# Errands of a node pass: neighbours by shifts over partitions, rows turned by DVE, scans in pieces

### What is the reference?

```python
h = relu(layernorm(x)); x = x + gat(h, edge_index, edge_attr_64)            # 8 heads, softmax over incoming edges
h = relu(layernorm(x)); x = x + rgcn_block(h, src, dst, edge_type, edge_weight)
h = relu(layernorm(x)); x = x + rgcn_bases(edge_index, edge_type, h)        # two inner layers, mean per (relation, dst)
h = relu(layernorm(x)); x = x + sage(h, edge_index)                         # mean over segments of dst = src ids
# rgcn_bases: agg = segment_sum(x[src], rel * N + dst) / max(cnt[rel, dst], 1)
# sage:       mean = segment_sum(x[nbr], dst) / max(cnt[dst], 1); x @ W1.T + b1 + mean @ W2.T + b2
```

### What was edited?

Pieces of the errands are re-timed and their means replaced. The previous and next keys (`prev`, `nxt`) come by four shifted SBUF transfers instead of a round trip through DRAM; edge-ordered rows are turned on DVE (32 x 32 blocks) and go to DRAM in runs of 32 elements; the scans over 5120 columns go in pieces of 1024, one to a step; the second-order records are loaded after a gap of 18 steps (`SP_GAP`). The scatters go five to a step from step -2 instead of four from step 0; the errands of SP start at step 8 and those of DVE at step 9 instead of 11 and 11.

```diff
+    def turned_blocks(row, buf):
+        for b in range(2):
+            n = min(32, ET - 32 * b)
+            for j in range(4):
+                yield (row[b * 32 * P:(b * 32 + n) * P].rearrange("(t q) -> t q", q=P)
+                       [:, 32 * j:32 * (j + 1)], buf[32 * j:32 * j + n, 32 * b:32 * (b + 1)])
+    CH, SP_GAP = 1024, 18
     def errands_sp(sp):
 ...
             sp.dma_start(rec3, rec_d.rearrange("(t q) c -> q t c", q=P)).then_inc(loaded[j], 16)
             yield
             sp.wait_ge(cols[j], 1)
-            sp.dma_start(row_d[0:1, 0:1], ends[0:1, 0:1]).then_inc(wrote[j], 16)
-            sp.dma_start(row_d[0:1, EP + 1:EP + 2], ends[0:1, 1:2]).then_inc(wrote[j], 16)
-            sp.dma_start(by_edge(row_d[0, 1:EP + 1]), col[:, 1:ET + 1],
-                         allow_slow_non_contiguous=True).then_inc(wrote[j], 16)
+            sp.dma_start(prev[1:P, :], col[0:P - 1, 1:ET + 1]).then_inc(back[j], 16)
+            sp.dma_start(prev[0:1, 1:ET], col[P - 1:P, 1:ET]).then_inc(back[j], 16)
+            sp.dma_start(nxt[0:P - 1, :], col[1:P, 1:ET + 1]).then_inc(back[j], 16)
+            sp.dma_start(nxt[P - 1:P, 0:ET - 1], col[0:1, 2:ET + 1]).then_inc(back[j], 16)
+            yield
             if j == 0:
-                sp.dma_start(by_edge(m.row_d[1, 0:EP]), m.relc[:, :],
-                             allow_slow_non_contiguous=True).then_inc(wrote[0], 16)
+                sp.wait_ge(rel_out, 1)
+                for to, frm in turned_blocks(m.row_d[1, 0:EP], relT):
+                    sp.dma_start(to, frm).then_inc(rel_wrote, 16)
 ...
+                yield
+            sp.wait_ge(flags[j], 1)
+            for to, frm in turned_blocks(row, keepT):
+                sp.dma_start(to, frm).then_inc(kept[j], 16)
             yield
-            sp.wait_ge(wrote[j], 80 if j == 0 else 48)
-            sp.dma_start(prev, by_edge(row_d[0, 0:EP]), ...).then_inc(back[j], 16)
-            sp.dma_start(nxt, by_edge(row_d[0, 2:EP + 2]), ...).then_inc(back[j], 16)
-            yield
-            sp.wait_ge(flags[j], 1)
-            sp.dma_start(by_edge(row_d[2 - j, 0:EP]), keep, ...).then_inc(kept[j], 16)
-            yield
-            sp.wait_ge(kept[j], 16)
+            sp.wait_ge(kept[j], 128)
             if j == 0:
 ...
-                for _ in range(10):
+                for _ in range(SP_GAP):
                     yield
         sp.wait_ge(counted_all, 1)
         sp.dma_start(kp, m.row2_d[1:2, 0:EP]).then_inc(kp_in, 16)
 ...
     def errands_pool(pool):
 ...
-                if k % 4 == 3:
+                if k % 5 == 4:
                     yield
 ...
     def errands_dve(dve):
 ...
         dve.sem_inc(cols[0], 1)
         yield
-        yield
-        flag(0, m.dstc, m.posidx)
-        yield
+        link(dve.transpose(relT, rel))
+        dve.sem_inc(rel_out, 1)
 ...
+        flag(0, m.dstc, m.posidx)
+        yield
         yield
 ...
-        link(dve.tensor_scalar(sA[0:R, :], sL[0:R, :], m.part[0:R, :], None, ALU.is_equal))
+        for z in range(2):
+            w = slice(z * EP // 2, (z + 1) * EP // 2)
+            link(dve.tensor_scalar(sA[0:R, w], sL[0:R, w], m.part[0:R, :], None, ALU.is_equal))
+            yield
+        for a in range(0, EP, CH):
+            link(dve.tensor_tensor_scan(sF[0:R, a:a + CH], sK[0:R, a:a + CH], sA[0:R, a:a + CH],
+                                        sF[0:R, a - 1:a] if a else 0.0, ALU.mult, ALU.add))
+            yield
+        for a in range(EP, 0, -CH):
+            w = slice(a - 1, a - CH - 1 if a > CH else None, -1)
+            link(dve.tensor_tensor_scan(sA[0:R, w], keep_next[:, w], sF[0:R, w],
+                                        sA[0:R, a:a + 1] if a < EP else 0.0, ALU.mult, ALU.max))
+            yield
+        link(dve.transpose(sF[0:32, 0:EP // 2], sA[0:32, 0:EP // 2]))
         yield
-        link(dve.tensor_tensor_scan(sF[0:R, :], sK[0:R, :], sA[0:R, :], 0.0, ALU.mult, ALU.add))
+        link(dve.transpose(sF[0:32, EP // 2:EP], sA[0:32, EP // 2:EP]))
         yield
-        link(dve.tensor_tensor_scan(sA[0:R, ::-1], keep_next[:, ::-1], sF[0:R, ::-1], 0.0, ...))
-        yield
-        to_edge_major(dve, link, sA, sF, cnt)
 ...
         dve.sem_inc(counted_all, 1)
-        yield
 ...
-                if b % 2:
-                    yield
             dve.tensor_tensor(to4, to4, bc(sel, NB), ALU.mult)
+            yield
 ...
-        yield
         dve.wait_ge(loaded[1], 16)
         link(dve.tensor_copy(m.srcc[:, 1:ET + 1], srec32[:, :, 0]))
         dve.sem_inc(cols[1], 1)
         yield
-        yield
         flag(1, m.srcc, m.to_node)
         yield
         yield
-        yield
         dve.wait_ge(kp_in, 16)
-        link(dve.tensor_tensor_scan(running, kp, ...[1, EP], 0.0, ALU.mult, ALU.add))
+        for a in range(0, EP, CH):
+            link(dve.tensor_tensor_scan(running[:, a:a + CH], kp[:, a:a + CH], ...[1, CH],
+                                        running[:, a - 1:a] if a else 0.0, ALU.mult, ALU.add))
+            if a + CH < EP:
+                yield
 ...
-    SP_AT, POOL_AT, DVE_AT = 11, 0, 11
+    SP_AT, POOL_AT, DVE_AT = 8, -2, 9
```

More of the change, by code:

```diff
@@ L613, in nodes @@
     yrow = [cuth(GD) for _ in range(2)]
-    prev, nxt, keep, last, lastc, far, sel, valid, spot, cntc = (cuth(ET) for _ in range(10))
+    prev, nxt, last, lastc, far, sel, valid, spot = (cuth(ET) for _ in range(8))
+    keep, rel, keepT, relT = (cuth(64) for _ in range(4))
     cnt, oh, mixes, ends = cuth(ET * R), cuth(ET * R), cuth(ET * R), cuth(4)
@@ L655, in nodes @@
     dve_own, side_own = sem("n_dve"), sem("n_side")
[L656 to L661, removed]
+    moved, loaded, cols, back, flags, kept = ([sem(f"n_{k}{j}", 0) for j in range(2)] for k in
+                                              ("moved", "loaded", "cols", "back", "flags", "kept"))
+    cleared, rel_out, rel_wrote, keeps, rel_in, counted_all, kp_in, run_out, run_wrote, run_in = (
+        sem(f"n_{k}", 0) for k in ("cleared", "rel_out", "rel_wrote", "keeps", "rels", "counted", "kp",
+                                   "run_out", "run_wrote", "run_in"))
     def ln(v, g):
@@ L679, in by8 @@
         return ap.rearrange("p (t r) -> p t r", r=R)
-    def by_edge(row):
-        return row.rearrange("(t q) -> q t", q=P)
+    def turned_blocks(row, buf):
[5 more added lines that the diff above has]
+    CH, SP_GAP = 1024, 18
     def errands_sp(sp):
-        for j, (rec_d, rec3, row_d, col) in enumerate(
-                ((m.rec_d, srec3, m.row_d, m.dstc), (m.rec2_d, srec32, m.row2_d, m.srcc))):
+        for j, (rec_d, rec3, row, col) in enumerate(
+                ((m.rec_d, srec3, m.row_d[2, 0:EP], m.dstc), (m.rec2_d, srec32, m.row2_d[1, 0:EP],
+                                                              m.srcc))):
@@ L687, in errands_sp @@
             sp.wait_ge(moved[j], ET * 16)
+            sp.wait_ge(cleared, 1)
             sp.dma_start(rec3, rec_d.rearrange("(t q) c -> q t c", q=P)).then_inc(loaded[j], 16)
             yield
-            sp.wait_ge(cleared, 1)
             sp.wait_ge(cols[j], 1)
-            sp.dma_start(row_d[0:1, 0:1], ends[0:1, 0:1]).then_inc(wrote[j], 16)
-            sp.dma_start(row_d[0:1, EP + 1:EP + 2], ends[0:1, 1:2]).then_inc(wrote[j], 16)
-            sp.dma_start(by_edge(row_d[0, 1:EP + 1]), col[:, 1:ET + 1],
-                         allow_slow_non_contiguous=True).then_inc(wrote[j], 16)
@@ L696, in errands_sp @@
-            if j == 0:
-                sp.dma_start(m.row_d[2:3, EP:EP + 1], ends[0:1, 2:3]).then_inc(wrote[0], 16)
-                sp.dma_start(by_edge(m.row_d[1, 0:EP]), m.relc[:, :],
-                             allow_slow_non_contiguous=True).then_inc(wrote[0], 16)
-            yield
-            sp.wait_ge(wrote[j], 80 if j == 0 else 48)
[L702 to L705, removed]
@@ L706, in errands_sp @@
-            yield
-            sp.wait_ge(flags[j], 1)
-            sp.dma_start(by_edge(row_d[2 - j, 0:EP]), keep,
-                         allow_slow_non_contiguous=True).then_inc(kept[j], 16)
-            yield
-            sp.wait_ge(kept[j], 16)
+            sp.dma_start(prev[1:P, :], col[0:P - 1, 1:ET + 1]).then_inc(back[j], 16)
+            sp.dma_start(prev[0:1, 1:ET], col[P - 1:P, 1:ET]).then_inc(back[j], 16)
+            sp.dma_start(nxt[0:P - 1, :], col[1:P, 1:ET + 1]).then_inc(back[j], 16)
@@ new lines, in errands_sp @@
+            sp.dma_start(nxt[P - 1:P, 0:ET - 1], col[0:1, 2:ET + 1]).then_inc(back[j], 16)
+            yield
+            if j == 0:
+                sp.wait_ge(rel_out, 1)
+                for to, frm in turned_blocks(m.row_d[1, 0:EP], relT):
+                    sp.dma_start(to, frm).then_inc(rel_wrote, 16)
+                sp.dma_start(m.row_d[2:3, EP:EP + 1], ends[0:1, 2:3]).then_inc(rel_wrote, 16)
+                yield
+            sp.wait_ge(flags[j], 1)
+            for to, frm in turned_blocks(row, keepT):
+                sp.dma_start(to, frm).then_inc(kept[j], 16)
@@ L712, in errands_sp @@
+            yield
```

(66 more changed lines are left out.)

### Where does the old version spend its time?

One profiled execution on the slowest core, in us unless ns is written; L12 is line 12 of the kernel. 1 busy time (PEld: TensorE's weight loads), 2 busy tenths in 40 slices (PEclk: granted clock), 3 DMA queues, 4 the chain that ended last, 5 costly groups with the idle time before them and its releaser, 6 DMA issues. The chain is left out here.

```text
span 2339.6 us, 24656 instructions
## 1 busy us (share of the span) xinstructions
PE 1713.0 (73%) x7424; PEld 1183.1 (51%) x7424; DVE 1469.7 (63%) x3860; ACT 767.6 (33%) x1349; POOL 825.0 (35%) x632
## 2 busy tenths in 40 slices
PE   3662689874878999899255459999699969994333
PEld 2452566653656777677133245665355535553223
DVE  4894677764888877775388847564266627874222
ACT  0011556643545766565022134443111101111000
POOL 0001555542544333332755251200631042322776
PEclk9995899997989999999555579999899979997667
DMA  4003334478723489442444131111421121111322
GB/s 116 0 0 95 131 143 160 155 88 111 155 108 143 169 145 185 147 160 117 124 138 138 60 117 63 63 37 37 131 76 54 45 81 53 61 50 41 127 88 76
DMA packets 145696, 233.36 MB, mean 100 GB/s; under 512 B 77451, under 2 KB 103060, under 8 KB 139669
## 3 DMA queue, kind: packets, MB, share of 16 engines
q1 hardware_dynamic: 123180, 175.48, 26.6%
q0 software_dynamic: 22400, 56.46, 8.3%
HBM read 92.23 MB, written 142.04 MB: 100 GB/s over the span
## 5 line engine op out<-in xcount | busy, mean ns | idle before, releaser
L1930 PE MATMUL PS<-xs,big 128*128 128x512 f32 x640 | 286.0, 601 | 0.0
L888 POOL TENSOR_TENSOR xs<-xs,bias_b 128x1024 f32<-128x1024 f32 (+1 forms) x40 | 92.7, 2317 | 441.3 <-ACT xs L451 441.3
L1047 PE MATMUL PS<-w,hT 128*128 128x272 f32 x632 | 170.0, 415 | 47.2 <-DVEq L928 34.8
L496 PE MATMUL PS<-hT,wr 128*128 128x512 f32 (+1 forms) x400 | 189.5, 619 | 18.7 <-ACT hT L982 16.5
L1930 PEld LDWEIGHTS PS<-xs,big 128*128 128x128 f32 x640 | 120.9, 194 | 138.1 <-issue 138.1
L469 PE MATMUL PS<-ident,big 128*128 128x128 f32 x400 | 65.8, 319 | 162.3 <-DMA big<-H_d,srec 114.3
L487 PE MATMUL PS<-wr,h 128*128 128x256 f32 x628 | 145.6, 385 | 22.3 <-ACT h L1003 22.1
L1047 PEld LDWEIGHTS PS<-w,hT 128*128 128x128 f32 x632 | 124.0, 202 | 73.2 <-DVEq L928 36.0
L1059 PE MATMUL PS<-w1t,h 128*128 128x256 f32 x628 | 157.9, 398 | 0.6 <-ACT h L982 0.6
L469 PEld LDWEIGHTS PS<-ident,big 128*128 128x128 f32 x400 | 55.3, 165 | 177.5 <-DMA big<-H_d,srec 118.3
L487 PEld LDWEIGHTS PS<-wr,h 128*128 128x128 f32 x628 | 116.6, 191 | 45.1 <-issue 30.8
(11 more groups left out here) (265 smaller groups left out, 3624.2 us busy)
## 6 DMA issues: line engine op xcount, KB each, us to landing
xt_d<-xh SPq DMA_DIRECT2D x39, 1056.0 KB
xs<-in_x SPq DMA_DIRECT2D x39, 512.0 KB, 4.3
hn_d<-xh SPq DMA_DIRECT2D x39, 512.0 KB, 2.6
yn_d<-xh SPq DMA_DIRECT2D x39, 512.0 KB, 3.0
out<-xs SPq DMA_DIRECT2D x39, 512.0 KB, 2.9
hn_d<-big SPq DMA_DIRECT2D x10, 512.0 KB, 4.8
hn_d<-h SPq DMA_DIRECT2D x10, 512.0 KB, 3.8
rt_d<-big SPq DMA_DIRECT2D x10, 512.0 KB, 2.7
```

Of the source, the lines that this page charges most:

```text
L496: last = pe.matmul(ps[:, f * 512:f * 512 + n * P], w[:, c * D + f * P:c * D + (f + 1) * P], hT[:, c * 512:c * 512 + n * P], start=(c == 0) ...
L888: pool.tensor_tensor(out, x, row.unsqueeze(1).to_broadcast([P, n, D]), ALU.add)\
L1047: last = pe.matmul(ps[:, i * 512:i * 512 + WX], hT0[:, c * 512 + t * P:c * 512 + (t + 1) * P], m.w0[:, c * WX:(c + 1) * WX], start=(c == 0 ...
L1930: last = pe.matmul(ps[:, z * 512:(z + 1) * 512], rT[g % 2][:, c * 512 + t * P:c * 512 + (t + 1) * P], wb[:, c * NB * D + z * 512:c * NB * ...
```

### How fast was the old version?

| what | value |
| --- | --- |
| time, median of 3 (lowest to highest) | 2330.6 us (2328.48 to 2332.87) |
| the profiled execution: its time, its span | 2341.32 us, 2339.6 us |
| busy share of the span: PE, DVE, POOL, ACT | 73%, 63%, 35%, 33% |
| mean granted TensorE clock | 0.869 |
| row addition of DVE (L943), one to a step: first, 39th | starts at 234.70 us, 1073.42 us |
| POOL in the step of 401.20 us | four scatters (L737) from 400.04 us, then additions (L888) of 2.35 us at 405.82 and 408.13 us |

### What did the forecast say?

Node-pass steps, with errands in DVE's in-order list, were taken to bound the gain: 704.5 + 25 + 24 + 11 = 764 us instead of 838.7, some 74 less; rounded down a little for slips, 2259 us, range 2236 to 2290.

### What happened to the run time?

Change in run time: -3.8%.

| | before | after |
| --- | --- | --- |
| time, median (lowest to highest) | 2331.73 us (2328.48 to 2336.82) | 2245.07 us (2243.55 to 2246.11) |
| ratio, 95% interval | | 0.9623 (0.9605 to 0.9641) |
| profiled span | 2339.6 us | 2242.8 us |
| first and 39th row addition | 234.70, 1073.42 us | 233.66, 975.57 us |
| the 38 steps between them | 838.7 us | 741.9 us |

The medians differ by 86.7 us, the two profiled executions by 96.8, because the profiled execution of before lay about 10 us above its median. Nearly all of it is in the node pass: what lies behind the 39th row addition, from 1073 us before and from 976 us after, lasts 1266 and 1267 us.

What follows compares the result with a forecast made beforehand.

Steps and rivals of the forecast that it cites:

- 38 steps of 18.54 us: Node pass, first to 39th row addition: 704.5 us if all steps last 18.54, against 838.7 before; at most 134 us returns.
- scatters: POOL, node pass: about 14 full steps instead of 20; 42 us at 3.0 each, taken as 25 for the fifth scatter's shift.
- three meetings of SP and DVE: Node pass, second half: second-order records, shifted neighbours, running-sum row; each repeats the 9.80 us situation, about 24 us together.
- two errands of 5 us, fuller start: Node pass: two errands of some 5 us and the fuller start add about 11 us together.
- wait of 30.41 us: DVE, node pass: wait for neighbours sent through DRAM one element at a time; removed by issuing loads a step or two ahead.
- a piece of about 2.2 us: DVE, node pass: three scans of 10.81 us become pieces of about 2.2 us, small enough for a step's slack.
- the wait of 9.80 us: Node pass: wait for the records, 9.80 us, removed because the load is issued a step or two ahead.
- The rival: Node pass: late short-run transfers, three meetings and two hand-overs at 30.41 us each, scatters 42; near 2404 us; chance of slower 0.03.

### Why was the prediction right, and which term was off?

The forecast was 2259 us in a range of 2236 to 2290; the kernel took 2245.07, 86.7 us less than before (ratio 0.9623, 0.9605 to 0.9641). It counted 38 steps of the node pass, each from one row addition of DVE to the next, at 18.54 us, the length of a late step whose errands cost nothing visible, and added what the scatters and the new waits would cost. The frame held: all of the gain is in the node pass, where the 38 steps fell from 838.7 to 741.9 us in the profiles, and the barrier passes it on to the end. A meeting, in the table, is a step in which DVE waits for a transfer that SP issues only in that step; the two errands of 5 us are those of DVE that compute the edges' coefficients.

| term | forecast | measured in the profile |
| --- | --- | --- |
| 38 steps of 18.54 us | 704.5 us | 704.5; 15 steps last 18.53 or 18.54 us |
| scatters | 25 us | 6.7 us over 16 x 18.54 in the first 16 steps, the fuller start in it |
| three meetings of SP and DVE | 24 us | 26.5 us |
| two errands of 5 us, fuller start | 11 us | 4.3 us for the two errands |
| sum | 764 us | 741.9 us |

The terms were 22 us too high. The forecast in time was only 14 us off, because its 74 us of gain were worked out from an execution of before that lay 10 us above the median: against that same execution the gain was 96.8.

**The main cause** is the term that was mis-sized, the scatters: where POOL's two additions fall against DVE's tiny scale operations (128 x 4 values, 0.16 us each). Before, four scatters, 5.8 us together, pushed the additions exactly onto them; in one such step a tiny operation took 5.25 us, and eight steps in a row took 19.6 to 23.3. A fifth scatter pushes the additions behind them, and early steps last 18.32. In the changed kernel with four scatters again the time rose by 46 us to 2291.3; with four scatters and 1.3 us of useless POOL work behind them it fell to 2237.0, no longer than the changed kernel itself. So neither the number of scatters nor POOL's work cost the time, but the moment at which the additions start. The prediction saw this shift and gave it only part of its worth: it put 14 steps with scatters at 42 us, lowered that to 25 for the shift, and 6.7 were measured.

The Trainium skill, "SBUF — State Buffer", section "Who interferes with whom", calls this an exclusive lock: a DVE instruction with two SBUF inputs contends with a GpSimd (here POOL) instruction that reads SBUF, and the order of issue decides which of them blocks. The traces agree that one blocks the other: 5.25 us for 0.16 under POOL's additions, and the other way round, with the filling, five POOL additions beside scan pieces took 3.66 to 3.73 us instead of 2.36. Which was issued first cannot be read from the recorded starts: the operation of 5.25 us starts 0.56 us ahead of the first addition's record (405.26 and 405.82) and ends with the second one. Why one hold covers both additions was not tested.

**The waits.** The prediction removed DVE's wait of 30.41 us for the neighbours' keys, which went through DRAM one element at a time. That this wait was on the path was right: with the shifted transfers alone put into the kernel before, its step fell from 49.97 to 23.60 us and the time by 25.2. Before, the rows moved one element at a time also held SP's queue: one ordinary store took 18.64 us to issue behind them. The forecast of new waits was right too: counting yields showed three meetings, the trace has waits of 7.66, 10.38 and 7.33 us, and with SP's side issued one step earlier (`SP_GAP` 17 instead of 18) they are gone and the kernel takes 22.6 us less (2222.5). The change gives back that much of its own gain.

**The scans.** That a piece of about 2.2 us hides in a step and a whole scan of 10.8 does not was right: with whole scans put back the kernel took 28.1 us more, and in the profile the three steps that hold them were 24.7 us longer.

**The parts do not add.** Five scatters to a step alone, in the kernel before, gave 28 us, not 46: by the trace DVE's waits were still there, ACT and DVE came late against POOL behind them, and the collisions came back in the second order's steps. Five scatters in the kernel before with only the waits taken out were not run, so this reading is not tested. Nor was what the wait of 9.80 us and SP's hold-ups gave by themselves.

**The rival** to the forecast, in which the transfers in short runs land as late as the old ones and the kernel gets slower, did not come: DVE waited for no transfer ahead of the scans, so the row of flags in runs of 32 elements was there in time, and the three meetings cost 26.5 us together instead of 30.41 each.

### What carries over to other kernels?

When a tiny operation now and then takes thirty times its own time, look at what the other engine runs at that moment, and move the start of that work, even by doing more in front of it, before trying to shorten it. Lengthen the errand list of an in-order engine only in pieces smaller than the step's slack, and place each transfer one step ahead of its use: the pairs that meet in one step can be counted from the yields. Judge such parts together, since a wait that stays may undo the phase that another part has set.

### What did the runs show of the hardware that was not expected?

- A scatter of 0.97 us takes 1.96 when it starts beside DVE's row addition with both inputs in SBUF (POOL at 287.22, DVE busy from 287.11 to 288.33). It lasts about as if it had begun only when the addition ended. In the kernel before, 60 scatters started beside no row addition and took 0.95 to 1.15 us; the 20 that started beside one took up to 1.97.
- Useless work can save time: 1.32 us of memsets to a step took 54 us off the kernel with four scatters. DVE's tiny operations beside the memsets (from 291.93) kept their 0.16 us.
- The phase is not fixed by the code of a step alone. The same first steps lasted 18.32 us in the changed kernel's profile, and two of them 22.54 and 20.70 in that of the kernel with whole scans. What decided it was not found.
- Early steps that carry five scatters (18.32 us) are shorter than steps with none (18.54). In the latter one tiny operation, L434, still takes 2.25 us under POOL's second addition, so 18.54 was no lower bound for a step.
